# Two-layer graph kernel: vector loops shifted by three chunks, pair products in six slots, y split during the last block

## The edit

ScalarE's and VectorE's loops over blocks of the first pass are shifted: an iteration starts with the accumulators of block b (`take_acc`, `act_lo_part(b, 0)`) and then goes through chunks 3 to 18, the last three of which are chunks 0 to 2 of the next block. On VectorE `act_lo_part(b, 0)` thereby stands ahead of the split of chunk 3 instead of behind it. The pair banks on TensorE are issued three to a chunk after chunks 10 to 15, not four to a chunk after chunks 11 to 14; the weighing follows three chunks later in VectorE's order and is no longer cut off at chunk 15, where 12 of the 16 stood in a row. The auxiliary product comes one chunk earlier. Six pieces of y are split during the last block of the first pass, the seventh at slot 5 of the opening (it was at slot 11), and GpSimd splits no pieces of y any more.

```diff
-FIRST_PASS = {"mlp": (1, 2, 3), "merge": 5, "turn": 8, "aux": 10, "pair": lambda n: 11 + n // 4}
+FIRST_PASS = {"mlp": (1, 2, 3), "merge": 5, "turn": 8, "aux": 9, "pair": lambda n: 10 + n // 3}
-    y_pieces_at = [0, 1] + [2 * g - 1 for g in range(2, BLOCKS - 1)] + [2 * LATE, 2 * LATE + 2]
-    pool_pieces = range(2, BLOCKS - 1)
+    EARLY_PIECES = BLOCKS - 2
+    y_early_at = [2 * n + 6 for n in range(EARLY_PIECES)]
+    y_late_at = [5, 2 * LATE, 2 * LATE + 2]
...
-            with pool.Fori(0, BLOCKS - 1) as b:
+            with pool.Fori(0, BLOCKS) as b:
                 keep_and_sum(b)
-            for n in pool_pieces:
-                y_lo_part(n)
-            keep_and_sum(BLOCKS - 1)
...
             def node_work(b, at, end):
-                return plan([(LAG, lambda: act_lo_part(b, 0))]
-                            + [(LAG + at["mlp"][n], lambda n=n: act_lo_part(b, n + 1)) for n in range(LAYERS - 1)]
+                return plan([(LAG + at["mlp"][n], lambda n=n: act_lo_part(b, n + 1)) for n in range(LAYERS - 1)]
...
-                            + [(min(LAG + at["pair"](n), end), lambda n=n: weigh(b, n)) for n in range(BANKS)])
+                            + [(LAG + at["pair"](n), lambda n=n: weigh(b, n)) for n in range(BANKS)])
...
-            with ve.Fori(0, BLOCKS - 1) as b:
-                work = node_work(b, FIRST_PASS, CHUNKS - 1)
-                for c in range(CHUNKS):
-                    adj_lo_part(b + 1, c)
-                    for step in work.get(c, []):
-                        step()
+            def first_pass_block(b, early):
+                act_lo_part(b, 0)
+                work = node_work(b, FIRST_PASS)
+                for c in range(LAG, CHUNKS + LAG):
+                    adj_lo_part(b + 1, c)
+                    if c in early:
+                        y_lo_part(early.index(c))
+                    for step in work.get(c, []):
+                        step()
+            for c in range(LAG):
+                adj_lo_part(1, c)
+            with ve.Fori(0, BLOCKS - 2) as b:
+                first_pass_block(b, [])
+            first_pass_block(BLOCKS - 2, y_early_at)
...
-            for at in range(2 * CHUNKS):
+            act_lo_part(BLOCKS - 1, 0)
+            for at in range(LAG, 2 * CHUNKS):
                 adj_lo_part(BLOCKS, at)
-                if at in y_pieces_at and y_pieces_at.index(at) in vector_pieces:
-                    y_lo_part(y_pieces_at.index(at))
+                if at in y_late_at:
+                    y_lo_part(EARLY_PIECES + y_late_at.index(at))
```

More of the change, by code:

```diff
@@ L59, in two_layer_graph_kernel @@
                 + [slice(c * PER_CHUNK, (c + 1) * PER_CHUNK) for c in range(LATE, CHUNKS)])
-    y_pieces_at = [0, 1] + [2 * g - 1 for g in range(2, BLOCKS - 1)] + [2 * LATE, 2 * LATE + 2]
-    pool_pieces = range(2, BLOCKS - 1)
-    vector_pieces = [n for n in range(len(y_pieces)) if n not in pool_pieces]
+    EARLY_PIECES = BLOCKS - 2
+    y_early_at = [2 * n + 6 for n in range(EARLY_PIECES)]
+    y_late_at = [5, 2 * LATE, 2 * LATE + 2]
     x_tiles = x.rearrange("(t p) d -> p t d", p=P)
@@ L203, in two_layer_graph_kernel @@
         y_lo_ready = sem("y_lo_ready")
-        pool_y_lo_ready = sem("pool_y_lo_ready")
         kept_in = sem("kept_in")
@@ L467, in node_work @@
             def node_work(b, at):
-                return plan([(LAG - 1, lambda: take_acc(b, 0)), (LAG - 1, lambda: take_acc(b, 1))]
-                            + [(LAG + at["mlp"][n], lambda n=n: mlp_relu(b, n)) for n in range(LAYERS)]
+                return plan([(LAG + at["mlp"][n], lambda n=n: mlp_relu(b, n)) for n in range(LAYERS)]
                             + [(LAG + at["merge"] + 1, lambda: root(b + len(BATCHES))),
@@ L535, in _ @@
             pair_hi_part()
-            with sc.Fori(0, BLOCKS - 1) as b:
-                work = node_work(b, FIRST_PASS)
-                for c in range(CHUNKS):
-                    adj_hi_part(b + 1, c)
-                    for step in work.get(c, []):
-                        step()
             def y_hi_part(n):
@@ L554, in take_accy @@
                 nc.scalar.activation(act_f32[:, parity, :], acc_y[parity][:], ACT.Copy).then_inc(accy_out, 1)
+            def first_pass_block(b, early):
+                take_acc(b, 0)
+                take_acc(b, 1)
+                work = node_work(b, FIRST_PASS)
+                for c in range(LAG, CHUNKS + LAG):
+                    adj_hi_part(b + 1, c)
+                    if c in early:
+                        y_hi_part(early.index(c))
+                    for step in work.get(c, []):
+                        step()
+            for c in range(LAG):
+                adj_hi_part(1, c)
+            with sc.Fori(0, BLOCKS - 2) as b:
+                first_pass_block(b, [])
+            first_pass_block(BLOCKS - 2, y_early_at)
+            take_acc(BLOCKS - 1, 0)
+            take_acc(BLOCKS - 1, 1)
             work = node_work(BLOCKS - 1, SECOND_PASS)
-            for at in range(2 * CHUNKS):
+            for at in range(LAG, 2 * CHUNKS):
                 adj_hi_part(BLOCKS, at)
-                if at in y_pieces_at:
-                    y_hi_part(y_pieces_at.index(at))
+                if at in y_late_at:
+                    y_hi_part(EARLY_PIECES + y_late_at.index(at))
                 for step in work.get(at, []):
@@ L673, in weigh, with node_work @@
                                         ALU.mult).then_inc(prod_done, 1)
-            def node_work(b, at, end):
-                return plan([(LAG, lambda: act_lo_part(b, 0))]
-                            + [(LAG + at["mlp"][n], lambda n=n: act_lo_part(b, n + 1)) for n in range(LAYERS - 1)]
+            def node_work(b, at):
+                return plan([(LAG + at["mlp"][n], lambda n=n: act_lo_part(b, n + 1)) for n in range(LAYERS - 1)]
                             + [(LAG + at["merge"], lambda: add_residual(b)),
@@ L769, in finish @@
                                                ALU.add).then_inc(out_ready, 1)
-            work = node_work(BLOCKS - 1, SECOND_PASS, 2 * CHUNKS - 1)
-            for at in range(2 * CHUNKS):
+            act_lo_part(BLOCKS - 1, 0)
+            work = node_work(BLOCKS - 1, SECOND_PASS)
+            for at in range(LAG, 2 * CHUNKS):
                 adj_lo_part(BLOCKS, at)
-                if at in y_pieces_at and y_pieces_at.index(at) in vector_pieces:
-                    y_lo_part(y_pieces_at.index(at))
+                if at in y_late_at:
+                    y_lo_part(EARLY_PIECES + y_late_at.index(at))
                 for step in work.get(at, []):
@@ L932, in _ @@
                     if t.start == c * PER_CHUNK:
[L933 to L936, removed]
+                        pe.wait_ge(y_lo_ready, n + 1)
                 if c == 0:
```

## What the kernel has to compute

```python
h = relu(layernorm(x))                                   # x: 4096 x 128, adj: 4096 x 4096
o1 = adj @ h;   h1 = o1 + (1 + eps1) * o1                # the same with x2, eps2, W2, b2 for h2
for i in range(3): h1 = relu(h1 @ W1[i].T + b1[i])
x = x + concat(h1, h2) @ Wm.T + bm
h = relu(layernorm(x))
node = h @ V1                                            # 4096 x 16
hw = einsum('nc,kcf->nkf', h, V2)                        # V2: 16 x 128 x 128
y = einsum('nk,nkf->nf', node, hw)
return x + relu(adj @ y + node @ b)
```

## Baseline

| what | us |
|---|---|
| median of 3 runs (lowest, highest) | 741.25 (740.78, 742.12) |
| profiled execution, its time | 741.12 |
| profiled execution, span | 739.4 |
| PE (TensorE matmul) busy | 697.1 (94%) |
| DVE (VectorE) busy | 544.5 (74%) |
| ACT (ScalarE) busy | 378.8 (51%) |
| POOL (GpSimd) busy | 256.5 (35%) |
| PE busy in 100 to 170 us, a stretch of the first pass | 69.08 of 70 |
| PE busy in 445 to 540 us, the change from first to second pass | 88.87 of 95 |
| PE busy in 540 to 739 us, the second pass | 187.57 of 199 |

### One profiled run, no edit

The page is one execution under the profiler, slowest core; times in us unless marked ns, Lnnn a source line. Parts: engine busy times, 40 slices in busy tenths (PEclk is TensorE's granted clock), DMA queues, the critical chain, the costliest instruction groups (busy, mean ns, idle before and its releaser), DMA issues.

```text
span 739.4 us, 10583 instructions
## 1 busy us (share of the span) xinstructions
PE 697.1 (94%) x3090; PEld 563.0 (76%) x3090; DVE 544.5 (74%) x718; ACT 378.8 (51%) x485; POOL 256.5 (35%) x214
## 2 busy tenths in 40 slices
PE   3987999999999999999999999999799899999997
PEld 2766888788778878877887887788578668888885
DVE  6899565965666586566658657565988889999996
ACT  4756642543363254336325433642575367877774
POOL 3266007503900750390085049008636910000000
PEclk9999999999999999999999999999999999999999
DMA  8929552445154244515514451583589699999960
GB/s 289 351 79 338 170 171 87 144 150 188 48 182 169 83 153 154 175 57 184 169 72 165 146 171 58 192 288 115 177 289 379 216 303 408 400 383 391 381 252 29
DMA packets 53507, 150.81 MB, mean 204 GB/s; under 512 B 5088, under 2 KB 17408, under 8 KB 53360
## 3 DMA queue, kind: packets, MB, share of 16 engines
q1 hardware_dynamic: 51984, 145.77, 56.6%
q0 software_dynamic: 1504, 4.81, 1.7%
HBM read 144.27 MB, written 6.29 MB: 204 GB/s over the span
## 4 chain that ended last, share of the span: by engine, by line
PE 75%; DVE 13%; issue 4%; ACT 3%; POOL 3%; DMA 1%; DVEq 0%; POOLq 0%; SPq 0%; ACTq 0%
PE bank L797 23%; PE bank L799 22%; PE bank L798 22%; DVE adj_lo L585 7%; DVE normed L632 2%; PE bank L853 2%; POOL psums L382 2%; PE bank L842 2%; ACT adj_hi L419 1%; PE bank L839 1%; PE bank L840 1%; PE bank L867 1%; DVE act_lo L641 1%; DMA adj_raw<-adj_t 1%; POOL psums L378 1%
## 5 line engine op out<-in xcount | busy, mean ns | idle before, releaser
L585 DVE TENSOR_TENSOR adj_lo<-adj_raw,adj_hi 128x1024 fp32r<-128x1024 f32 x208 | 284.3, 1391 | 60.7 <-ACT adj_hi L419 55.5
L419 ACT ACTIVATE adj_hi<-adj_raw 128x1024 fp32r<-128x1024 f32 x160 | 168.9, 1061 | 175.1 <-PE bank L799 168.3
L797 PE MATMUL bank<-adj_hi,h_hi 128*128 128x512 f32 x512 | 206.4, 403 | 10.7 <-DVE adj_lo L585 6.4
L799 PE MATMUL bank<-adj_hi,h_lo 128*128 128x512 f32 x512 | 201.6, 394 | 0.0
L798 PE MATMUL bank<-adj_lo,h_hi 128*128 128x512 f32 x512 | 200.6, 392 | 0.0
L672 DVE TENSOR_TENSOR prod<-bank,node 128x512 f32<-128x512 f32 x128 | 85.2, 689 | 63.9 <-PE bank L799 60.1
L797 PEld LDWEIGHTS bank<-adj_hi,h_hi 128*128 128x128 f32 x512 | 97.0, 190 | 37.1 <-DVE h_lo L754 5.6
L797 PE MATMUL bank<-adj_hi,x_hi 128*128 128x512 f32 x256 | 103.6, 405 | 19.7 <-POOL x_lo L339 12.3
L799 PEld LDWEIGHTS bank<-adj_hi,h_lo 128*128 128x128 f32 x512 | 96.8, 189 | 21.8
L798 PEld LDWEIGHTS bank<-adj_lo,h_hi 128*128 128x128 f32 x512 | 97.2, 190 | 19.6
L382 POOL TENSOR_TENSOR psums<-psums,prod 128x512 f32<-128x512 f32 x64 | 103.6, 1619 | 5.5
(11 more groups left out here) (90 smaller groups left out, 705.0 us busy)
## 6 DMA issues: line engine op xcount, KB each, us to landing
adj_raw<-adj_t SPq DMA_DIRECT2D x208, 512.0 KB, 4.2
more_raw<-adj_t SPq DMA_DIRECT2D x48, 512.0 KB, 6.3
y<-x SPq DMA_DIRECT2D x8, 256.0 KB, 8.1
prod<-x SPq DMA_DIRECT2D x8, 256.0 KB, 9.4
x_kept<-x_new POOLq DMA_DIRECT2D x8, 256.0 KB, 2.5
node_b_kept<-node_b_new POOLq DMA_DIRECT2D x8, 256.0 KB, 3.0
x<-x_kept SPq DMA_DIRECT2D x8, 256.0 KB, 4.1
node_b<-node_b_kept SPq DMA_DIRECT2D x8, 256.0 KB, 4.6
```

What stands on the lines that cost most here:

```text
L419: nc.scalar.activation(adj_hi[:, c % RING, :], adj_raw[:, c % RAW_RING, :], ACT.Copy).then_inc(hi_ready, 1)
L585: nc.vector.tensor_tensor(adj_lo[:, c % RING, :], adj_raw[:, c % RAW_RING, :] if raw is None else raw, adj_hi[:, c % RING, :].bitcast(F32) ...
L797: nc.tensor.matmul(acc, hi, right_hi, start=start, stop=False)
L799: return nc.tensor.matmul(acc, lo, right_hi, start=False, stop=stop)
```

## Expected

TensorE was taken as the bound, busy 94% of the span. Waits of 5.5 + 3.6 + 1.9 = 11.0 us plus about 1.5 us made 12.5 us; seven tenths, 8.8 us, gave 732.5 us, range 728 to 739 us.

## Timing with the edit

Change in run time: -1.7%.

| | before | after |
|---|---|---|
| median of 4 runs (lowest, highest), us | 741.05 (740.78, 742.12) | 728.88 (727.52, 728.94) |
| ratio to before, 95% interval | | 0.9829 (0.9812 to 0.9846) |
| profiled execution: time, span, us | 741.12, 739.4 | 727.52, 725.8 |
| PE busy | 697.1 (94%) | 694.4 (96%) |
| DVE busy | 544.5 (74%) | 548.9 (76%) |

The kernel became 12.2 us faster by medians. The profiled execution of the changed kernel was its fastest run.

A forecast was written before the change was run, and what follows sets the result against it.

The forecast's parts named there:

- The change can only give back TensorE's waits: On TensorE, busy 94% of the span: no matmul is removed, so only its short waits at block boundaries can be regained.
- Of 12.5 us I expect seven tenths: Whole kernel: 8.8 us of gain expected, since some `adj_lo` waits belong to the second pass's opening and late y pieces remain.
- 11.0 us of listed waits: TensorE's waits, mostly at block boundaries: 5.5 us for `act_lo`, 3.6 us for `adj_lo`, 1.9 us for y's low part.
- The 1.5 us for the boundary before 100 us: Extra TensorE wait at a boundary before the listed stretch, estimated as 9.1 us over some six boundaries.
- Their cause is VectorE's order: Block boundaries: twelve weighings, 8.3 us together, behind chunk 15's split delay the next splits; `act_lo` queues behind chunk 3.
- GpSimd keeps pace narrowly: GpSimd's sums in the first pass: about 6 us a tile against about 6.5 us for TensorE's four pair banks and chunks.
- The six early pieces of y should be ready: Opening of the second pass: the six early pieces are split before it begins; 1.9 us counted for y's low part.
- One of the ways in which the forecast said the kernel could get slower: ScalarE waits at slot 5 for y's seventh piece; this or delayed VectorE splits: 0.5 us per boundary, near 745 us, slower 0.09.

## Looking back

### Why the prediction was right

It said 732.5 us, 728 to 739; measured were 728.88, near the lower end. Direction, place and first cause were right; the gain was under-sized (8.8 us forecast, 12.2 measured), and that the 12.5 us it started from came so near to the gain was luck, as shown below.

**The main cause.** VectorE's splits of the next block's first chunks, and `act_lo` with them, came too late at each block boundary, because all 16 weighings had to be through first and because GpSimd's sums of those weighings then ran beside the splits and stretched each from 1.2 to 2.1 us. TensorE lost 1.43 us in each of six boundaries, 8.6 us. The loop shift takes the splits of chunks 0 to 2 out from behind the last weighings. With the pair banks back in four slots, and the shift kept, a block still took 63.19 us (64.45 before, 63.02 after the change). With the old order kept and GpSimd's sums cut to 8 of each 128 columns, it took 63.20 us. Taking away either the order or the sums closes the gaps. Putting `act_lo` back behind the split of chunk 3 left a block at 63.02 us, and so did putting the split of y back; the six slots without the shift made the kernel slower, 749.7 us. The passage to the second pass gave 3.8 us more, half of it by the early split of y; together 12.4.

**"The change can only give back TensorE's waits."** Right: six blocks held 381.17 us of TensorE work in 386.71 us, and after the change 378.12 in 378.12.

**"Of 12.5 us I expect seven tenths."** This step failed. The forecast added up 11.0 us of listed waits between 100 and 560 us and 1.5 us for a boundary before 100 us, and took seven tenths of them. The sum had two errors that nearly cancelled, and then a discount that was not due. The listed waits were taken as the cost, but at one boundary 0.90 us of listed waits cost 1.41 us from start to start: a wait is listed only from the end of the matmul before, 0.16 us after the next should have started, and each break also delays the matmul after it by 0.10 us. The 1.5 us for the boundary before 100 us were not there: no weighings stand ahead of that one, and TensorE lists no wait there. And the discount for waits that would stay was wrong: in 100 to 560 us only 0.9 us of waits stand against the 11.0 that were summed (0.5 behind `adj_lo`, 0.4 behind an activation of ScalarE), apart from the layernorm wait of 1.4 us that is in both traces.

**"Their cause is VectorE's order."** Half of it. With `act_lo` alone moved ahead of the split of chunk 3, the old kernel took 735.9 us, 5.3 less, and a block 63.51 us. But GpSimd was not named as a cause, and with its sums cut and the old order kept a block took 63.20 us, as if the order had been changed. The stretched splits stood in the chain of waits from which the forecast worked (a piece of 1.76 us where a split's usual time is 1.23) and were read as queueing.

**"GpSimd keeps pace narrowly."** The forecast gave a tile's sum about 6 us, against 6.5 us in which TensorE gives its pair banks. That was too little: at the boundary shown two tiles' sums start 7.21 us apart (250.56 and 257.77 us). GpSimd falls behind, and VectorE waits for it in the midst of the weighings (1.24 us ahead of one group); but VectorE works some three chunks ahead of TensorE, which loses nothing by it in the six blocks. One of the ways in which the forecast said the kernel could get slower did come in part: ScalarE waited 3.81 us at slot 5 of the second pass's opening for the seventh piece of y, and the gap of TensorE behind it was 0.80 us from start to start. With the pair banks back in four slots the wait was 5.07 us and the gap 2.49 us.

**"The six early pieces of y should be ready."** Right. The forecast counted 1.9 us for them; with the split of y put back 1.9 us returned in the passage of the profiled executions, and the kernel took 730.3 us, 1.4 us more by medians, with overlapping intervals.

Open: how the 3.8 us in the passage divide. Putting the split of y back cost 1.90 us there and putting the pair banks back into four slots 2.95 us, together more than 3.79, so the parts overlap; the shift alone was not run.

### What to carry to other kernels

When a loop's work is cut at its last iteration, look at what stands behind the cut: a row of steps that each wait for the bound engine delays the first steps of the next iteration, which that engine needs at once. Let the late steps run over into the next iteration, ahead of any evening out of slots; the evening out alone cost 1% here. And compare an instruction's time in the critical stretch with its time elsewhere before calling a late one queued: 2.1 against 1.2 us pointed to the neighbour engine.

### What the runs showed of the hardware

A split of VectorE (two inputs in SBUF) and a sum of GpSimd slow each other. Beside sums a split took 2.08 us instead of 1.21; a sum of 128x512 took 2.2 us (4.38 for two) where others took 1.3; with the sums cut to 8 of each 128 columns a 0.25 us addition took 1.09 us beside a split while the splits kept 1.19 us. Weighings, with one input in PSUM, took 0.69 us throughout. The Trainium skill says in "SBUF — State Buffer", section "Who interferes with whom", that a VectorE instruction with two SBUF inputs contends with a GpSimd instruction that reads SBUF, over a shared port pair that is an exclusive lock, and that one with at most one SBUF input, outside the two-port perf modes, does not. The runs agree on who is slowed: the small additions grow by about what is left of the split (0.84 us, with an estimated 0.95 us left), and the weighings are not touched. With the large sums the exclusion is not complete: a split and a sum take 1.21 + 1.29 = 2.50 us apart, and beside each other about 2.1 to 2.2 us for the two.

TensorE's clock fell for a short time after some of the longer stops. With the split of y put back into the second pass's opening, TensorE stood from 518.41 to 521.33 us between starts; the stretch after it (granted clock in the column behind the busy times) reads:

```profile
521.30:524.40 3.10, 3.07 (x7) 2.48 (x8) 3.10 (x3) 0.14 (x1) 3.10 (x2) 0.50 0.73 236
524.40:530.00 5.60, 5.60 (x26) 4.54 (x25) 5.25 (x6) 4.90 (x8) 0.25 (x1) 1.00 0.50 168
```

0.50 is the lower level, 1.2 GHz; the matmuls start 0.43 us apart there instead of 0.23, and at 1.00, 2.4 GHz, again after 524.4 us. So a wait of 2.52 us cost more than itself in that run. With the pair banks back in four slots and the shift kept, a stop of 2.49 us from start to start, with some shorter breaks behind it, was followed by a granted clock of 0.50 from 525.7 to 528.0 us; with the six slots put alone into the old kernel, a stop of 2.48 us at a block boundary (264.24 to 266.72 us) was followed by 1.00.
